# The order of ScalarE's work within a slot, and output projections that pass through SBUF, in an attention stage

## The edit

A slot's ScalarE work used to be: score copies, the four T banks, at most two other banks, the exponentials, the rest of the banks. Now all other banks come ahead of the exponentials. The output projections' banks are emptied by ScalarE into a new SBUF tile, `more_rows`; VectorE adds them to the rows from there, four row tiles at once, one slot later. The stage's two pairs of bank semaphores become one.

```diff
+        more_rows = sb("more_rows", [P, 4, HB])
...
-                jobs += [("P", i + 2, x, "act") for x in (0, 1)] + [("out", i - 1, x, "dve") for x in (2, 3)]
+                jobs += [("P", i + 2, x, "act") for x in (0, 1)] + [("out", i - 1, x, "act") for x in (2, 3)]
...
-                jobs += [("out", i, x, "dve") for x in (0, 1)]
+                jobs += [("out", i, x, "act") for x in (0, 1)]
...
-                    before = order[n]
-                    pe.wait_ge(s_ra if before[3] == "act" else s_rd, info[before][1])
+                    pe.wait_ge(s_ra, info[order[n]][1])
...
+            def back(j):
+
+                _, pair, x, _ = j
+                w = full(j)
+                if x % 2 == 0 and pair:
+                    act.wait_ge(s_add, 2 * (pair - 1) + x // 2 + 1)
+                nc.scalar.activation(more_rows[:, x, :], w[:, :], ACT.Copy).then_inc(s_ra, 1)
...
-                for j in turned[2:] + others[:2]:
-                    turned_exps(j) if j[0] == "T" else other(j)
+                for j in turned[2:]:
+                    turned_exps(j)
+                for j in others:
+                    other(j)
                 if more:
                     exps(n)
-                for j in others[2:]:
-                    other(j)
...
-            def add_rows(j):
-                _, pair, x, _ = j
-                dve.wait_ge(s_fd, info[j][1])
-                t = pair // (H2 // 2) * T + 2 * x
-                nc.vector.tensor_tensor(rows[:, t:t + 2, :], rows[:, t:t + 2, :],
-                                        bank_of(j)[:, :].rearrange("p (t d) -> p t d", t=2), ALU.add).then_inc(s_rd, 1)
+            def add_rows(pair, h):
+                dve.wait_ge(s_ra, number("out", pair, 2 * h + 1))
+                t = pair // (H2 // 2) * T + 4 * h
+                nc.vector.tensor_tensor(rows[:, t:t + 4, :], rows[:, t:t + 4, :],
+                                        more_rows[:, 2 * h:2 * h + 2, :].rearrange("p x (t d) -> p (x t) d", t=2), ALU.add).then_inc(s_add, 1)
...
-                for j in turns(i, t):
-                    if j[0] == "out":
-                        if j[1] == 0 and j[2] == 0:
-                            dve.wait_ge(s_saved, 16)
-                        add_rows(j)
+                if t == 7 and 0 <= i < NPAIR:
+                    if i == 0:
+                        dve.wait_ge(s_saved, 16)
+                    add_rows(i, 0)
+                if t == 3 and 0 <= i - 1 < NPAIR:
+                    add_rows(i - 1, 1)
```

More of the change, by code:

```diff
@@ L587, in cope_stage @@
         s_mix, s_pm = sem("mixes_multiplied"), sem("mixes_ready")
-        s_fa, s_fd = sem("bank_full_for_act"), sem("bank_full_for_dve")
-        s_ra, s_rd = sem("bank_read_by_act"), sem("bank_read_by_dve")
+        s_fa = sem("bank_full")
+        s_ra, s_add = sem("bank_read"), sem("rows_added")
         s_kl, s_kt = sem("late_keys_ready"), sem("tail_keys_ready")
@@ L623, in cope_stage @@
         order = [j for i, t in slots for j in turns(i, t) if j[3]]
-        info, count = {}, {"act": 0, "dve": 0}
+        info, count = {}, {"act": 0}
         for n, j in enumerate(order):
@@ L669, in _ @@
                     if i > 0:
-                        sp.wait_ge(s_fd, number("out", i - 1, 3, "dve"))
+                        sp.wait_ge(s_fa, number("out", i - 1, 3))
                     sp.dma_start(wout[:, :], a["L0_attn_Wout"][col:col + P, :]).then_inc(s_wo, 16)
@@ L684, in take @@
                 if n >= 0:
-                    before = order[n]
-                    pe.wait_ge(s_ra if before[3] == "act" else s_rd, info[before][1])
+                    pe.wait_ge(s_ra, info[order[n]][1])
                 return bank_of(j)
             def full(j, last):
-                last.then_inc(s_fa if j[3] == "act" else s_fd, 1)
+                last.then_inc(s_fa, 1)
             def scores(n):
@@ L983, in recips @@
                 if 2 * pair + h:
-                    act.wait_ge(s_fd, number("out", pair if h else pair - 1, 1 if h else 3, "dve"))
+                    act.wait_ge(s_fa, number("out", pair if h else pair - 1, 1 if h else 3))
                 nc.scalar.activation(rcb.rearrange("p t (e d) -> p t e d", e=2),
@@ L1013, in other @@
                     table(j)
+                elif kind == "out":
+                    back(j)
                 else:
```

## The computation

```
q, k, v = heads(x @ Wq), heads(x @ Wkv)          # 16 heads of 64, 4 batches, 1024 positions
sim  = q @ k.T * 64 ** -0.5
G    = sigmoid(sim); P = minimum(reverse_cumsum(G), 63)
w    = P - floor(P)
sim += w * (q @ pos_emb)[ceil(P)] + (1 - w) * (q @ pos_emb)[floor(P)]
out  = softmax(sim) @ v
h    = h + concat_heads(out) @ Wout + b_out
```

## Baseline

| | before |
|---|---|
| time, median of 3 runs | 4792.98 us (4791.26 to 4795.79) |
| the profiled execution's own time | 4794.68 us |
| its span | 4793.1 us |
| VectorE busy | 3639.2 us (76%) |
| TensorE busy | 3909.6 us (82%) |
| ScalarE busy | 2423.4 us (51%) |
| GpSimd busy | 195.0 us (4%) |
| mean granted TensorE clock | 0.887 |

### One profiled run, no edit

How to read it: one execution, slowest core, us unless ns; L and a number is a source line. 1 busy time by engine, 2 the same in 40 slices (tenths; PEclk the granted TensorE clock), 3 DMA queues, 4 the chain that set the end, 5 groups by cost and what they waited for, 6 DMA issues and landing times. The chain is left out here.

```text
span 4793.1 us, 53426 instructions
## 1 busy us (share of the span) xinstructions
PE 3909.6 (82%) x20680; PEld 2426.6 (51%) x20680; DVE 3639.2 (76%) x3376; ACT 2423.4 (51%) x4159; POOL 195.0 (4%) x212
## 2 busy tenths in 40 slices
PE   7998458888888888888888888888888876179992
PEld 3433335555555555555555555555555544146661
DVE  3666399999999999999999999999999994100002
ACT  3555136566666666666656666665666654011110
POOL 2000000000000000000000000000000000400005
PEclk9999678889998989899989889998989887589996
DMA  2000200000000000000000000000000000122213
GB/s 56 1 9 12 68 5 5 5 5 5 17 5 5 6 5 5 5 6 17 5 5 6 5 5 5 17 5 5 6 5 5 5 2 2 64 95 70 70 44 114
DMA packets 86666, 94.11 MB, mean 20 GB/s; under 512 B 19936, under 2 KB 75168, under 8 KB 86432
## 3 DMA queue, kind: packets, MB, share of 16 engines
q1 hardware_dynamic: 76576, 61.53, 4.2%
q0 software_dynamic: 9856, 29.37, 1.9%
HBM read 61.52 MB, written 29.36 MB: 19 GB/s over the span
## 5 line engine op out<-in xcount | busy, mean ns | idle before, releaser
L1092 DVE TENSOR_TENSOR f<-f,tmp 128x2480 f32<-128x2480 f32 (+21 forms) x736 | 1183.2, 1608 | 25.2
L1087 DVE SCALAR_TENSOR_TENSOR tmp<-p,tab 128x2480 f32<-128x2480 f32 (+21 forms) x736 | 1186.6, 1612 | 15.7
L893 ACT ACTIVATE exT<-bank 128x512 f32<-128x512 f32 x1024 | 545.2, 609 | 285.8 <-PE bank L719 285.8
L901 ACT ACTIVATE sx<-score 128x1024 f32<-128x1024 f32 x512 | 511.3, 1025 | 341.5 <-PE score L708 341.5
L908 ACT ACTIVATE ex<-sx,nmx 128x1024 f32<-128x1024 f32 x512 | 583.1, 1146 | 171.9 <-DVE nmx L1103 171.7
L1103 DVE TENSOR_REDUCE nmx<-sx 128x1 f32<-128x1024 f32 x512 | 597.0, 1206 | 81.8 <-ACT sx L901 78.6
L705 PE MATMUL score<-k,q 64*128 64x512 f32 x2048 | 599.8, 706 | 60.3 <-DVE f L1092 60.3
L719 PE MATMUL bank<-ident,ex 128*128 128x128 f32 x4096 | 537.4, 277 | 96.0 <-ACT exT L893 69.9
L719 PEld LDWEIGHTS bank<-ident,ex 128*128 128x128 f32 x4096 | 450.4, 141 | 189.1 <-issue 158.8
L733 PE MATMUL pv<-exT,values 128*64 128x256 f32 x4096 | 471.7, 383 | 7.6 <-DVE prod L1114 6.8
L705 PEld LDWEIGHTS score<-k,q 64*128 64x128 f32 x2048 | 219.4, 223 | 332.4 <-issue 325.4
(11 more groups left out here) (171 smaller groups left out, 4247.8 us busy)
## 6 DMA issues: line engine op xcount, KB each, us to landing
w<-in_L_ffn_w SPq DMA_DIRECT2D x16, 1024.0 KB, 11.4
x<-sorted_rows SPq DMA_DIRECT2D x8, 1024.0 KB, 6.3
sorted_results<-y POOLq DMA_DIRECT2D x8, 1024.0 KB, 11.1
turned_rows<-hT SPq DMA_DIRECT2D x4, 1024.0 KB, 4.3
saved_rows<-rows SPq DMA_DIRECT2D x1, 4096.0 KB, 14.0
hT<-turned_rows SPq DMA_DIRECT2D x4, 1024.0 KB, 5.3
wqk<-in_L_attn_Wq SPq DMA_DIRECT2D x32, 128.0 KB, 2.3
wqk<-in_L_attn_Wkv SPq DMA_DIRECT2D x32, 128.0 KB, 2.5
```

The source lines that it names most:

```text
L893: nc.scalar.activation(exT[:, e, 4 * h:4 * h + 4, t % 2 * P:(t % 2 + 1) * P], w[:, :].rearrange("p (k q) -> p k q", k=4), ACT.Copy).then_i ...
L901: nc.scalar.activation(sx[e][:, :], score[e][:, :], ACT.Copy).then_inc(s_cp, 1)
L1087: chain.link(nc.vector.scalar_tensor_tensor(line.rearrange("p (c r) -> p c r", r=PER), p2[:, a0:a1, :, :].rearrange("p a t r -> p (a t) r" ...
L1092: last = nc.vector.tensor_tensor(part, part, line, ALU.add)
```

## Forecast, written ahead of the run

VectorE was taken as the attention stage's bound. Waits of 4.4 us and additions of 0.3 us made 4.7 us a pair, 4.3 kept; 30 x 4.3 = 129 us, so 4793 - 129 = 4664 us, 8 times in 10 between 4635 and 4725.

## On the chip

The edit saved 1.8% of the run time.

The changed kernel takes 4711.16 us (median of 4 runs, 4703.42 to 4712.14) against 4794.39 us before (4791.26 to 4798.94): a ratio of 0.9816, with a 95% interval of 0.9802 to 0.9829. That is 83 us less, where 129 us were forecast; the time lies inside the forecast range of 4635 to 4725 us.

The account below looks back on a forecast made before the run.

Parts of the forecast that it names:

- Which engine sets the pace: Attention stage: VectorE is the bound, with 98.07 us of work in a 104 us stretch, against TensorE 90.6 and ScalarE 65.
- One origin for both waits: VectorE's waits for output bank (2.8 us) and score copies (1.6 us) both come from ScalarE's gate-slot stall; 4.4 us a pair goes.
- Merged row additions save 0.3 us a pair: On VectorE, two pairs of row additions, 1.48 us each, become two of 1024 elements, about 1.2 us each: 0.3 us less.
- Only 0.4 us a pair lost again, to transposes that start up to 1 us later: TensorE: some transposes start up to 1 us later, with little slack, so 4.3 us of the 4.7 a pair is kept.
- A gain in nearly 30 pairs: Attention stage: nearly 30 pairs of heads have gates behind them, each gaining 4.3 us, 129 us in all.
- TensorE waits for both exponentials and becomes the bound: Four reordered slots: TensorE waits 2.3 us each, 9.2 us a pair against 5.8 won; kernel near 4893 us; slower 0.05.
- The milder form: TensorE spends more of the time at its lower clock, which would only halve the gain; no chance of its own given.

## Review

### Why the time fell by 83 us, and not by 129

**The main cause of the gain.** ScalarE used to stand before the exponentials of the gate slot, waiting for the maxima, with full gate banks behind them; TensorE stood 5.8 us a pair before the third gate bank, was late in the next slot, and made VectorE, the busiest engine, wait 2.8 us for the output banks and 1.6 us for the score copies. Emptying the banks first takes all of that away. The number that shows it: with the order on ScalarE changed alone, the kernel took 4692.1 us against 4798.0 us before, and VectorE's wait before the untouched row additions was gone. That the slot of the gates is where it starts is shown less directly: with the exponentials last in that slot only, and the output projections through SBUF, TensorE's wait for the gate banks was gone and VectorE waited only at the first tile of a pair, and the kernel took 4730.5 us. The time lies inside the forecast range, but the 46 us that are missing have other reasons than the one for which the prediction made its discount.

**Which engine sets the pace: right.** The prediction took VectorE to be the bound, with 98 us of work in a stretch of 104 us, about one pair. (A pair was 105.8 us, with 99.9 us of it.) VectorE's busy time stayed at 3640 us and its idle time fell. With TensorE's wait for the last hinge sum moved behind the first tile's products as well, VectorE waited nowhere and a pair took 101.5 us.

**One origin for both waits: right.** VectorE's waits for the output banks and for the score copies were forecast to go together, by 4.4 us a pair. The measured pairs, 105.8 us long, had 2.76 + 1.55 = 4.31 us of these waits, and neither is left in its place after the change; what is left at the first tile's score copies, 0.3 to 2.8 us, has another origin, told below.

**Merged row additions save 0.3 us a pair: wrong.** This term was to come from four additions of 0.68 us becoming two of 1.2 us. With the order on ScalarE changed alone, and so four additions straight from their banks, a pair in which VectorE waits nowhere took 101.4 us; with merged additions and the moved hinge wait it took 101.5 us. The additions' own durations are smaller (2.45 against 2.73 us a pair), but VectorE's busy time over the whole kernel is not (3640.0 against 3639.2 us). One part is seen: an addition in the last slot but one also filled the time between the last hinge sum and the next pair's first, which has to wait for it, and without it VectorE stands 0.10 us there. The rest was not isolated. The Trainium skill, "Perfetto Trace Analysis", section "Optimizing Scalar/DVE Operations", puts VectorE's overhead per instruction at about 125 ns on PSUM and 60 ns on SBUF, and says that grouping can help where the engine is saturated. By its figures the merging would save an estimated 4 x 125 - 2 x 60 = 380 ns a pair; the trace has 280 ns in the durations, and the runs show no saving in the period.

**Only 0.4 us a pair lost again, to transposes that start up to 1 us later: the step that failed.** Of 4.7 us won a pair the prediction kept 4.3. The discount was too small and put in the wrong place. The transposes' delays cost nothing that VectorE saw. What it missed was the round trip at the end of each pair. With TensorE early, the first tile's scores start the moment VectorE's last hinge sum is in, and VectorE needs their copies about 4 us later. The prediction did not look at this dependency, though TensorE's wait on the hinge sums stood in the trace of before with 0.3 us a pair. Two things made it too tight. The row addition, which had lain between the last hinge sum and the maxima and gave 1.2 us, was moved behind the maxima, so that VectorE waits 0.26 us even when the scores run at 2.4 GHz; this wait is before the second maximum, whose score copy ScalarE makes only behind two banks of transposes. And in 12 of 29 pairs the scores ran at the lower clock in part or in whole, 4.0 to 5.1 us in place of 2.7, and VectorE waited 1.6 us, once 2.8. Together: 17 x 0.27 + 11 x 1.59 + 2.79 = 24.9 us of the 29 x 4.31 = 125 us that had been won. That this trip is the cause was shown by taking the products of queries and keys out of it: with TensorE's wait for the last hinge sum moved behind them every wait went and a pair took 101.5 us. The kernel took 4667.8 us, 43 us less, of which 29.0 us lie in the 29 pairs; most of the rest lies ahead of the stage's first hinge sum, where the moved wait cannot act.

**A gain in nearly 30 pairs: right in kind.** 29 pairs were measured from one to the next. The thirtieth is the stage's first: the stretch that holds it got 5.7 us shorter, but the profiled execution had come 6.6 us later to the stage's first hinge sum, where nothing that the change moves has run yet. The last two pairs behaved otherwise. From the hinge sums of the last pair to the end of the stage, where slots wait on each other and not on VectorE's work, the time grew from 174.8 to 181.9 us; why was not isolated. TensorE was busy 144.1 us there against 136.6 us, at a mean granted clock of 0.89 against 0.92. With 4.5 us in the later stages and 1.0 us net ahead of the 29 pairs, 12.6 us were lost outside them. In sum: 129 us forecast, less 24.9 us of waits that came back, 12.6 us outside the 29 pairs, 4.3 us that the thirtieth was to bring besides and some 3 us of overlap and rounding make 84, and the profiled executions differ by 84.7 us.

**TensorE waits for both exponentials and becomes the bound: did not happen.** This was the forecast's strongest way to a slower kernel. ScalarE makes the exponentials of the gate slot while TensorE is at the next scores and products. The milder form, low clock for more of the time, was to halve the gain. It did happen, if little (0.887 to 0.882 in the mean of the profiled execution, 0.90 both times over the 29 pairs), and within the pairs its cost lay at one place; the prediction had not named that place.

**The passage through SBUF was not needed.** With the order on ScalarE changed alone the kernel takes 4692.1 us and with the passage on top, the output banks copied to SBUF by ScalarE and added from there, 4711.2 us. The passage alone, with the old order, gave 46 us: VectorE no longer waited for the output banks, and only part of that wait came back at the score copies. Once TensorE is early it has nothing to give: it adds 2.4 us of copies a pair to ScalarE, and it takes the addition out of the round trip. With the addition put back inside the trip, ahead of the maxima, the kernel took 4694.4 us. But of those 17 us only some 3 lay in the pairs. Nor is the passage's price the whole 19 us: between the profiled executions only 5.9 us of it lie in the 29 pairs (2965.8 against 2971.7 us), and 7.7 us lie ahead of the stage's first hinge sum, where no output projection has run. How much of the 5.9 us is the trip and how much the place of the low-clock stretches stays open.

### What to carry to other kernels

An engine that works in program order should not stand before an instruction with a late input while others have full buffers behind it; look for the buffer whose wait starts a train of lateness, and not for the instruction where the bottleneck engine happens to stand. When such a stall is taken away, look for dependencies that start and end on the bottleneck engine: they cost nothing while the other engines are late for another reason, and come out next. A wait should stand ahead of the first instruction that reads the data, not ahead of the group that this instruction is in.

### What the runs showed of the hardware

The place of low-clock stretches is part of the schedule. Before, no score of a pair's first tile ran slow, in 29 pairs. After the change it was 12 of 29, in a pattern that came back every five pairs (512.0 us). With the order alone it was every second pair (101.4 and 103.4 us, 204.8 us together) once the pattern had settled, and with the addition inside the trip every pair but the first. In all three a pair took 102.3 to 102.5 us on average, though VectorE's waits were of other sizes, and moving 1.2 us of VectorE's work was enough to change the pattern. Nor did the idle time just ahead decide it alone: with the order alone TensorE stood idle 3.19 us ahead of the scores that ran at full clock, and 3.14 us ahead of those that did not. Two adjacent pairs of the kernel with the addition inside the trip:

```profile
2196.70:2299.00 102.30, 89.88 (x539) 57.33 (x537) 99.86 (x72) 67.55 (x118) 0.72 (x1) 0.93 0.02 6
2299.00:2401.50 102.50, 87.87 (x537) 56.61 (x536) 100.04 (x72) 68.84 (x121) 0.52 (x1) 0.95 0.02 6
```

TensorE had more of the full clock there than in the changed kernel (0.93 and 0.95 against 0.88 to 0.92 a pair), and was yet at the lower clock just at the place where it counts. A mean clock says little; what matters is the clock on the few matmuls in a round trip with the bottleneck engine. Whether the common mean of 102.4 us comes from the clock's own rhythm was not tested; a kernel that no longer depended on those matmuls left it.
